# Four attention layers on eight cores: group norm by a deviations product, bias columns in the weight products, and a new order at both ends of the last layer

**Profile.** How to read it: one execution, slowest core, us unless ns; L and a number is a source line. 1 busy time by engine, 2 the same in 40 slices (tenths; PEclk the granted TensorE clock), 3 DMA queues, 4 the chain that set the end, 5 groups by cost and what they waited for, 6 DMA issues and landing times.

```text
span 361.2 us, 4753 instructions; the slowest of 8 cores (355.7 to 361.2 us)
## 1 busy us (share of the span) xinstructions
PE 343.6 (95%) x1853; PEld 239.4 (66%) x1853; DVE 219.1 (61%) x354; ACT 167.6 (46%) x301; POOL 156.2 (43%) x92
## 2 busy tenths in 40 slices
PE   8799999999999999999799999799999999999993
PEld 6668888788888878878599767564445454433431
DVE  2554769753866796535976489178877777701014
ACT  1133355520534653424874314645456566678720
POOL 1010456500005554001892516545557775789920
PEclk9869999999999999999999999969999999999999
DMA  7830000000000000000000045478000000000011
GB/s 172 280 82 0 1 2 0 1 2 0 2 0 0 2 1 3 0 0 2 0 2 0 7 103 124 117 168 184 2 2 0 2 1 0 2 1 3 0 58 58
DMA packets 6438, 12.48 MB, mean 35 GB/s; under 512 B 1584, under 2 KB 1776, under 8 KB 6416
## 3 DMA queue, kind: packets, MB, share of 16 engines
q1 hardware_dynamic: 5936, 11.64, 12.3%
q0 software_dynamic: 192, 0.39, 0.4%
q10 hardware_dynamic: 288, 0.15, 0.2%
HBM read 4.80 MB, written 1.05 MB: 16 GB/s over the span
## 4 chain that ended last, share of the span: by engine, by line
PE 78%; DVE 13%; DMA 3%; ACT 2%; issue 1%; SPq 1%; POOL 0%; DVEq 0%; ACTq 0%
PE banks L382 32%; PE banks L699 9%; PE banks L710 9%; PE banks L672 6%; PE banks L515 5%; PE banks L717 4%; DVE half_max L1245 3%; DMA xa<-in_x 2%; DVE full_max L1150 2%; PE banks L462 2%; PE banks L739 2%; DVE row_max L1148 2%; DVE turned L1156 1%; PE banks L406 1%; PE banks L465 1%
## 5 line engine op out<-in xcount | busy, mean ns | idle before, releaser
L1245 DVE TENSOR_REDUCE half_max<-banks 128x1 f32<-128x512 f32 x96 | 59.7, 681 | 24.6 <-PE banks L672 24.6
L382 PE MATMUL banks<-turned,v_hi 128*128 128x512 f32 (+1 forms) x224 | 62.4, 365 | 0.0
L984 POOL TENSOR_TENSOR rden<-den,neg_one 128x1 f32<-128x1 f32 x24 | 13.0, 542 | 89.3 <-ACT probs L842 89.2
L699 PE MATMUL banks<-turned 97*128 97x512 f32 x128 | 49.2, 429 | 0.3 <-ACT h L942 0.3
L986 POOL TENSOR_TENSOR probs<-probs,rden 128x1024 f32<-128x1024 f32 x24 | 45.5, 1895 | 1.9
L672 PE MATMUL banks<-turned 96*128 96x512 f32 x96 | 41.0, 437 | 3.6 <-DMA turned<-u_hi 3.0
L382 PEld LDWEIGHTS banks<-turned,v_hi 128*128 128x128 f32 x224 | 39.2, 189 | 6.3 <-issue 0.7
L699 PEld LDWEIGHTS banks<-turned 97*128 97x128 f32 x128 | 23.9, 194 | 28.0 <-issue 11.5
L382 PE MATMUL banks<-turned,v_lo 128*128 128x512 f32 (+1 forms) x112 | 40.3, 360 | 0.0
L842 ACT ACTIVATE probs<-banks,bias 128x1024 f32<-128x1024 f32 x24 | 26.8, 1117 | 28.0 <-DVE bias L1151 25.2
L1156 DVE TENSOR_TENSOR turned<-banks,turned 128x512 fp32r<-128x512 f32 x48 | 30.8, 684 | 13.1 <-ACT turned L848 13.1
(11 more groups left out here) (167 smaller groups left out, 647.2 us busy)
## 6 DMA issues: line engine op xcount, KB each, us to landing
raw<-in_w SPq DMA_DIRECT2D x4, 512.0 KB, 7.3
turned<-u_lo SPq DMA_DIRECT2D x24, 64.0 KB, 2.0
turned<-v_lo SPq DMA_DIRECT2D x12, 128.0 KB, 2.4
turned<-v_hi SPq DMA_DIRECT2D x12, 128.0 KB, 2.3
turned<-u_hi SPq DMA_DIRECT2D x18, 64.0 KB, 2.0
xa<-in_x SPq DMA_DIRECT2D x2, 512.0 KB, 6.8
out<-xa SPq DMA_DIRECT2D x4, 256.0 KB, 2.5
raw<-in_w SPq DMA_DIRECT2D x1, 768.0 KB, 8.9
```

The lines of the kernel that those rows point to most:

```text
L382: ins = mm(dst, lhs[i], rhs[j], start=first and n == 0, stop=last and n == 2)
L699: mm(dst, stacks[g][1][0:ST + 1, jt // TCH, hd, tile(jt % TCH)], stacks[g][0][0:ST + 1, ch, hd, :], start=True, stop=True).then_inc(ring3_ ...
L1245: nc.vector.tensor_reduce(half_max[:, n % 2, m // NCH, m % NCH:m % NCH + 1], max_bank(c), AX_X, ALU.max).then_inc(max3_done, 1)
```

**Old kernel.**

- time, median of 3 runs: 362.19 us (361.92 to 363.01)
- profiled execution, its own time: 363.24 us
- span of its slowest core: 361.2 us (cores 355.7 to 361.2)
- TensorE busy: 343.6 us (95%)
- VectorE, ScalarE, GpSimd busy: 219.1, 167.6, 156.2 us
- share of TensorE in the chain that ended last: 78%
- share of VectorE in it: 13%

**Reference program.**

```python
def group_norm(x, w, b):              # 32 groups of 8 channels, eps 1e-6
    mu, var = xg.mean(axis=(2, 3, 4)), xg.var(axis=(2, 3, 4))
    return (xg - mu) * rsqrt(var + EPS) * w + b

# x: (8, 256, 32, 32) f32, N = 1024 positions
# layers 0 and 1: one head of 256 channels
h = group_norm(x); q, k, v = wq @ h + bq, wk @ h + bk, wv @ h + bv
x = x + wp @ (v @ softmax(q.T @ k / 16).T) + bp
# layer 2: q and k of 32 channels, no norm
x = gamma * (v @ softmax(q.T @ k).T) + x
# layer 3: 8 heads of 32 channels, the softmax over the query axis
q, k, v = split(w_proj.T @ x + b_proj)
p = softmax(q.T @ k / sqrt(32), over queries i)
x = w_out.T @ (p @ v) + b_out + x
```

**Modification.**

1. Group norm: a matrix of deviations (identity less group mean) is made once on GpSimd. One product gives each channel's deviation, ScalarE squares it from PSUM, and two products accumulate in one bank to the variance; the three VectorE steps go. Scale and shift are announced for each channel tile.
2. The bias bk stands as two more columns of wk in `raw`, so that the bias columns of the value weights come out of `make_u_weights` (258 columns, one bank a tile); 8 small products a layer go. The u weights are split tile by tile. The constant biases of both layers are made once, later.
3. Layers 0 and 1: the first two u products run together, ordered by which parts they need (`convolve_u_first`); layer 0 makes its value weights after them. 35 fillers stand at the start, 26 before.
4. Layer 3, start: the row transfer of block 0 is issued ahead of the last heads of a q stack, and the first 16 maxima wait for that stack's GpSimd heads alone. Five maxima a step, six before; the maxima are turned one step later.
5. Layer 3, end: one projection before the last denominators, the rest after the last weighing.

```diff
-ROWS_AT = 4
-PROJ_AT = 7
+ROWS_AT = 5
...
-        FILLER_BANK, FILLERS = 3, (26, 3)
+        FILLER_BANK, FILLERS = 3, (35, 3)
...
-            return min(MAX_FIRST + (STEP_MAX + 2) * s, STEP_MAX * (s + LEAD), (BLK - 1) * SINGLES)
+            return min(MAX_FIRST + (STEP_MAX + 1) * s, STEP_MAX * (s + LEAD), (BLK - 1) * SINGLES)
...
+            place_rows(0)
             stack(sp, POOL_STACK, range(POOL_HEADS, HG), stacked[POOL_STACK])
-            place_rows(0)
...
                 for t in range(CT):
                     for m in range(CT):
-                        ins = mm(banks[:, 0, t * C:(t + 1) * C], raw[:, l, 0, m, tile(t)], raw[:, l, 1, m, :], start=m == 0, stop=m == CT - 1)
-                ins.then_inc(uw_made[l], 1)
+                        ins = mm(banks[:, UW_BANKS[t], 0:VW], wq[l][:, m, tile(t)], wk[l][:, m, :], start=m == 0, stop=m == CT - 1)
+                    ins.then_inc(uw_made[l], 1)
...
-            def make_v_weights_bias(l, t):
-
-                for m in range(CT):
-                    ins = mm(banks[:, VW_BANK + t, C:VW], raw[:, l, 0, m, tile(t)], col(l, "bk")[:, m:m + 1].to_broadcast([P, VW - C]), start=m == 0, stop=m == CT - 1)
...
             def group_mean(l):
                 pe.wait_ge(mv_made[l], CT)
-                mm(banks[:, 6, 0:CT], gmean, mv[:, :, 0], start=True, stop=True).then_inc(gmean_made[l], 1)
+                pe.wait_ge(dev_mean_set, 1)
+                mm(banks[:, DMEAN_BANK, 0:CT], dev_mean[:, :], mv[:, :, 0], start=True, stop=True).then_inc(dmean_made, 1)
+                mm(banks[:, GMEAN_BANK, 0:CT], gmean, mv[:, :, 0], start=True, stop=True).then_inc(gmean_made, 1)
+                mm(banks[:, GVAR_BANK, 0:CT], gmean, mv[:, :, 1], start=True, stop=False)
...
+                    if k == 3:
+                        pe.wait_ge(vw_lo_done[l], 1)
...
+            def convolve_u_first(l):
+
+                parts = [(which, t) for t in range(CT) for which in range(2)]
+                for which, t in parts:
+                    pe.wait_ge(uw_hi_done[l], t + 1)
+                    pe.wait_ge(hi_done[l], t + 1)
+                    mm(banks[:, which, :], u_w[0][:, t, tile(which)], h_hi[:, t, chunk(0)], start=t == 0, stop=False)
+                for which, t in parts:
+                    pe.wait_ge(uw_lo_done[l], t + 1)
+                    mm(banks[:, which, :], u_w[1][:, t, tile(which)], h_hi[:, t, chunk(0)], start=False, stop=False)
+                for which, t in parts:
+                    pe.wait_ge(lo_done[l], t + 1)
+                    ins = mm(banks[:, which, :], u_w[0][:, t, tile(which)], h_lo[:, t, chunk(0)], start=False, stop=t == CT - 1)
...
+                by_pool = STACKS[POOL_STACK] == ("q", g, (ch,))
+                if m == (POOL_HEADS * NCH * TCH if by_pool else 0):
+                    pe.wait_ge(*stack_of("q", g, ch))
                 if m == 0:
-                    pe.wait_ge(*stack_of("q", g, ch))
-                    pe.wait_ge(pool_stacked, 3 * POOL_HEADS * DMA)
+                    if by_pool:
+                        pe.wait_ge(pool_stacked, 3 * POOL_HEADS * DMA)
...
-                if n == BLK - 1 and jt == PROJ_AT:
-                    for t in range(CT):
-                        project(0, t, range(NG))
-            for t in range(CT):
-                project(1, t, range(1))
+            project(0, 0, range(NG))
             denominators(STEPS3 // 2 - 2)
             add_denominators(STEPS3 - 2, False, False)
             pe.wait_ge(ring3_free, ring("score", STEPS3 - 1, HG - 1)[0] + 1)
             add_denominators(STEPS3 - 1, False, True).then_inc(den3_made, 1)
             weigh3(STEPS3 - 1)
+            project(0, 1, range(NG))
+            for t in range(CT):
+                project(1, t, range(1))
             for t in range(CT):
                 project(1, t, range(1, NG))
...
+            def square_deviations(l):
+                act.wait_ge(dmean_made, l + 1)
+                run(vv[:, :], banks[:, DMEAN_BANK, 0:CT], ACT.Square).then_inc(gvar_in, 1)
```

More of the change, by code:

```diff
@@ L111, in build @@
         q2, k2 = u_hi[0:ST, 0, :], u_hi[0:ST, 1, :]
-        raw = sb("raw", [P, 2, 4, CT, C])
+        RAW_QK, RAW_VP = 2 * CT * VW, 2 * CT * C
+        raw = sb("raw", [P, 2, RAW_QK + RAW_VP])
+        raw_qk = [raw[:, l, 0:RAW_QK].rearrange("p (a t c) -> p a t c", a=2, t=CT) for l in range(2)]
+        raw_vp = [raw[:, l, RAW_QK:].rearrange("p (a t c) -> p a t c", a=2, t=CT) for l in range(2)]
+        wq, wk = ([r[:, a] for r in raw_qk] for a in range(2))
+        wv, wp = ([r[:, a] for r in raw_vp] for a in range(2))
         u_w = [sb(f"u_w_{s}", [P, CT, C], F32R) for s in ("hi", "lo")]
@@ L129, in build @@
         ident, gmean = ident_mean[:, 0, :], ident_mean[:, 1, :]
+        dev_mean = sb("dev_mean", [P, P])
         ones = sb("ones", [P, D])
@@ L143, in build @@
         mv = sb("mv", [P, CT, 2])
-        gm, dm, vv, ve = (sb(n, [P, CT]) for n in ("gm", "dm", "vv", "ve"))
+        gm, vv, ve = (sb(n, [P, CT]) for n in ("gm", "vv", "ve"))
         neg_half = sb("neg_half", [P, CT])
@@ L155, in build @@
         qk3 = [[(split_at[4 * g + 2 * part], split_at[4 * g + 2 * part + 1]) for part in range(2)] for g in range(NG)]
-        v3 = raw[:, 0].rearrange("p a t c -> p (a t c)").rearrange("p (j c) -> p j c", j=NT)
-        heads = raw[:, 1].rearrange("p a t c -> p (a t c)").rearrange("p (g n) -> p g n", g=NG)
+        v3 = raw[:, 0, 0:NT * C].rearrange("p (j c) -> p j c", j=NT)
+        heads = raw[:, 1, 0:NG * N].rearrange("p (g n) -> p g n", g=NG)
         probs3 = [h.rearrange("p t n -> p (t n)"), probs[:, 0:2, :].rearrange("p b n -> p (b n)"), raw23[:, 0:HG * CH],
@@ L183, in build @@
         stats_made = sem("stats_made")
-        mv_made, gmean_made, gvar_in, gvar_made, ve_made, rstd_made, norm_made = (
-            sems(n, 2) for n in ("mv_made", "gmean_made", "gvar_in", "gvar_made", "ve_made", "rstd_made", "norm_made"))
+        dev_mean_set, bk_placed, t_bias_made = sem("dev_mean_set"), sem("bk_placed"), sem("t_bias_made")
+        mv_made, norm_made = sems("mv_made", 2), sems("norm_made", 2)
+        dmean_made, gmean_made, gvar_in, gvar_made, ve_made, rstd_made = (
+            sem(n) for n in ("dmean_made", "gmean_made", "gvar_in", "gvar_made", "ve_made", "rstd_made"))
         h_made = sems("h_made", 2)
@@ L227, in halves_turned @@
             return NCH * it + half + 1
-        VW_BANK = 4
-        BIAS_BANK, BIAS = 6, 8
-        FILLER_BANK, FILLERS = 3, (26, 3)
+        UW_BANKS, VW_BANK = (5, 3), 4
+        BIAS_BANK, BIAS, T_BIAS = 6, 8, 10
+        DMEAN_BANK, GMEAN_BANK, GVAR_BANK = 1, 2, 7
+        FILLER_BANK, FILLERS = 3, (35, 3)
         O_BIAS_BANK = 7
@@ L343, in _ @@
                 sp.dma_start(xa[:, t, :], x[:, t, :]).then_inc(x_loaded[t], DMA)
-            sp.dma_start(raw[:, 0, 0:2], w_gn[0][:, 0:2]).then_inc(wqk_loaded[0], DMA)
-            sp.dma_start(raw[:, 0, 2:4], w_gn[0][:, 2:4]).then_inc(wvp_loaded[0], DMA)
+            for a in range(2):
+                sp.dma_start(raw_qk[0][:, a, :, 0:C], w_gn[0][:, a]).then_inc(wqk_loaded[0], DMA)
+            sp.dma_start(raw_vp[0], w_gn[0][:, 2:4]).then_inc(wvp_loaded[0], DMA)
             sp.wait_ge(x_loaded[CT - 1], DMA)
-            sp.wait_ge(wqk_loaded[0], DMA)
-            sp.dma_start(raw[:, 1, 0:2], w_gn[1][:, 0:2]).then_inc(wqk_loaded[1], DMA)
-            sp.dma_start(raw[:, 1, 2:4], w_gn[1][:, 2:4]).then_inc(wvp_loaded[1], DMA)
+            sp.wait_ge(wqk_loaded[0], 2 * DMA)
+            for a in range(2):
+                sp.dma_start(raw_qk[1][:, a, :, 0:C], w_gn[1][:, a]).then_inc(wqk_loaded[1], DMA)
+            sp.dma_start(raw_vp[1], w_gn[1][:, 2:4]).then_inc(wvp_loaded[1], DMA)
             sp.dma_start(raw2, w2).then_inc(w2_loaded, DMA)
@@ L391, in make_u_weights @@
             def make_u_weights(l):
-                pe.wait_ge(wqk_loaded[l], DMA)
+                pe.wait_ge(wqk_loaded[l], 2 * DMA)
+                pe.wait_ge(bk_placed, l + 1)
                 if l:
@@ L405, in make_v_weights, with make_t_biases @@
                 for m in range(CT):
-                    mm(banks[:, VW_BANK + t, 0:C], raw[:, l, 2, m, tile(t)], raw[:, l, 3, m, :], start=m == 0, stop=m == CT - 1)
-            def make_v_weights_bias(l, t):
-                for m in range(CT):
-                    ins = mm(banks[:, VW_BANK + t, C:VW], raw[:, l, 0, m, tile(t)], col(l, "bk")[:, m:m + 1].to_broadcast([P, VW - C]), start=m == 0, stop=m == CT - 1)
+                    ins = mm(banks[:, VW_BANK, t * C:(t + 1) * C], wv[l][:, m, tile(t)], wp[l][:, m, :], start=m == 0, stop=m == CT - 1)
                 ins.then_inc(vw_made[l], 1)
             def make_u_bias(l):
-                pe.wait_ge(bq_wide_set, l + 1)
                 for t in range(CT):
                     for m in range(CT):
-                        mm(banks[:, BIAS_BANK, BIAS + t:BIAS + t + 1], raw[:, l, 1, m, tile(t)], col(l, "bq")[:, m:m + 1], start=m == 0, stop=m == CT - 1)
-                for m in range(CT):
```

(90 more changed lines are left out.)

4 lines of the change are left out of this document (2 added, 2 removed).

**Outcome.** Faster: a run takes 2.7% less time than it did.

The kernel after took 352.48 us, the median of four runs (351.99 to 354.46); the kernel before took 362.6 beside it. The ratio is 0.973 with a 95% interval of 0.9686 to 0.9775, so it is faster by 2.2 to 3.1%. The forecast was 350.2 us, with a range of 346.5 to 354.5. The profiled execution took 352.14 us, its slowest core 350.3 us.

A forecast was written before the change was run, and what follows sets the result against it. TensorE was taken to bound all five places, busy for 95% of the span. The terms summed to 13.6 us, taken as 12 because parts might become VectorE or ScalarE waits, giving 350.2 us, range 346.5 to 354.5.

The forecast's parts named there:

- First layer, 4.5 us forecast: First layer: 35 fillers reach almost to the statistics; a held clock saves 3 to 4 us, reordered products about 1.
- products ordered by what is ready and eight small ones gone give about 1 more: First layer: ordering products by readiness and dropping eight small ones saves about 1 us; a value-weights wait takes some back.
- Second layer, 1 us: Second layer: eight bias products of 0.95 us go and the norm's chain shortens by about half a microsecond; 1 us.
- Last layer, 4.4 us: Last layer's start: waits for the q stack and row transfer end about when the last unit product does; 4.4 us.
- Five maxima a step, 2 us: Last layer: steps shrink from 4.1 to 3.55 us, six later steps grow 0.25 us each; 2 us gained.
- End, 1.7 us: Kernel's end: the division starts earlier and projections fill TensorE's 1.74 us wait for it; 1.7 us.
- The other side, 364 us: Slower case, chance 0.03: late group mean with falling clock, value-weights stalls of 3 us per layer, block two waiting for rows.

**Why the prediction came out, and where it was wrong.**

The time was forecast as 350.2 us and measured as 352.48, inside the range. The gain has two main causes of like size. The 35 fillers at the start, 26 before, keep TensorE's clock up through the first layer on every core of the profiled execution: alone they brought 362.1 us down to 359.24. The early row transfer, with the split wait for the q stack, takes away TensorE's wait ahead of the last layer's maxima, and the slow restart behind it: alone it brought 358.94. The other edits gave less. Taken back singly, the rewritten front cost 1.3 us, five maxima a step 1.5 and the new order of the projections 1.5, with intervals that overlap the changed kernel's; where their gain lies is read from the stretches.

That the sum fell so near is in part luck: terms missed on both sides. It was cut by 1.6 us for waits on VectorE or ScalarE that did not come in that size (TensorE's one new wait on ScalarE, ahead of the first u product, is 0.5 us), while 2.8 us were lost to maxima and stores.

*First layer, 4.5 us forecast, 3 to 4 of it from a held clock.* Right in mechanism. The total is close, 5.1 us sooner at the first value product of the slowest core, because the clock gave more than forecast (18.8 us from the group mean to the values became 13.3, less 0.4 for a later group mean) and the rest gave nothing. With the fillers alone the eight cores had the same start of 24.5 to 25.9 us as the changed kernel. In the trace before, two of the eight cores had kept a granted clock of 1.00 after idling 0.9 and 1.3 us ahead of the group mean; the two that idled 1.8 and 1.9 us were granted 0.62, most of the stretch from 18 to 27 us at the lower level of 1.2 GHz, and came last. The forecast had read one core only. And 35 fillers don't hold the clock for certain: with the projections put back and the same front, two of eight cores idled 1.5 and 1.6 us, fell to 0.82 and 0.81 from 9 to 18 us and started their values at 27.3 and 27.5 us.

*First layer, "products ordered by what is ready and eight small ones gone give about 1 more".* This step failed. At a held clock the stretch from the group mean to the values took 13.2 us before and 13.3 after. Behind the variance product it shrank by 0.3 us only (12.2 to 11.9), as eight small products went and four of the second layer's moved in; ahead of it, it grew by 0.4, as two more products stand there and the VectorE steps saved had been hidden behind three fillers. With only the front of the program put back (norm, biases and u products of layers 0 and 1; 35 fillers kept), the kernel took 353.74 us against 352.48, intervals overlapping, and its traces put the loss in the second layer.

*Second layer, 1 us from eight bias products gone and a shorter norm.* Half: 0.55 us at a held clock. The variance followed the group mean 0.5 us sooner and the first u product came 0.8 sooner, but 0.26 went back before the values. Not foreseen: six of eight cores before lost 1.6 us more there, to a lower clock, and none of the changed kernel; two of the changed kernel's cores fell in the third layer instead, which cost them 1.0 and 0.6 us.

*Last layer, 4.4 us from the two waits, for the q stack and for the row transfer.* Right: with the row transfer alone the first weighing came 8.8 us after the last unit product on every core, on the slowest core 13.1 before, which is 4.3. Part of it is the clock again, which was 0.76 from 231 to 245 us on the slowest core after an idle time of 2.96 us; the two cores that idled 1.7 and 1.8 us there kept 1.00 and had only 2.0 us to gain. The Trainium skill, "TensorE: Matmul & The Clock Gate", section "HAM oscillation — how this bites in real kernels", describes a kernel whose TensorE waits for transfers, falls to its lower clock and starts the next work at it. The trace agrees on the slowest core: the score products after the wait took 0.63 us, and 0.40 once the wait was gone.

*Five maxima a step, 2 us.* Mis-sized. The step of six did shrink from 4.14 to 3.54 us, as estimated, but the six later steps, which now hold five maxima where they held four, grew by 0.47 us each and not by 0.25: five maxima still hold VectorE for 3.08 us with 0.46 idle, which makes up the whole step, and a step of four took 3.07. The first weighing came 1.2 us sooner and 0.6 went back behind it, thus 0.6 us. With six maxima put back, one core of the traced execution also ran into a stack transfer, waited 1.70 us for it on TensorE and lost 2.9 us in all, so five can be worth more than that on the core that is timed: with six the kernel took 354.0 us.

*End, 1.7 us from projections that fill TensorE's wait for the division.* Right up to the last addition, 1.80 us sooner; with the projections put back the 1.74 us of idle time returned. What was left out is the store behind it, which on the slowest core took 1.4 us more; why is open. This and the maxima are most of the difference between forecast and measurement.

*The other side, 364 us*, needed a falling clock in the first layer, a wait on the value weights and a wait of block two. None occurred in the profiled execution: the first layer's clock was 1.00 on every core, and on the slowest core TensorE shows no idle time at the new wait on the value weights, and none from 230 to 262 us, where block two's rows are made.

**What to carry to other kernels.**

Look at every core's clock and first stages before costing a chain: cores of one run whose input landed at different times can already have measured what the clock is worth. And check every core again after the change, as a fall avoided in one place can come back in another. Work taken off an engine counts only if nothing else stands in the same gap, so look at what the next instruction in the queue waits behind. Where one engine sends several transfers, issue the one that the next stage needs first, and let a consumer wait only for the part that it reads.

**What the runs showed of the hardware.**

- The clock's fall cost more than the idle time that came before it: one core of the kernel before idled 1.79 us and needed 18.8 us from group mean to values, most of 18 to 27 us at 1.2 GHz, where one that idled 1.33 us and kept 2.4 GHz needed 13.2. The loss did not grow with the idle time: one that idled 3.33 us needed 15.9. Over all eight kernels, the 18 of 64 traced cores whose clock fell in the first layer had idled 1.51 to 3.47 us ahead of the group mean, the others at most 1.43.
- It fell in the second layer too, with TensorE busy in every microsecond: 0.72 from 90 to 96 us on one core, 1.00 on another, in the same execution. Ahead of it stand products of one and two columns, 2.6 us of them in the trace before (0.95, 1.03 and 0.58), on the cores that kept the clock as well; the kernel after has 0.95 us of them there, and none of the 32 cores traced with that front lost time at this place. Sixteen of these 32 fell in the third layer instead, where TensorE had idled 1.0 and 0.6 us just before; a core that idled the same kept its clock. The cause isn't tested.
- On the slowest core a store of 256 KB landed 2.4 to 2.6 us after its issue in the kernel before and up to 3.9 us in the kernel after.
